# Hypergraph node pass: the subtraction from TensorE's sum in place of a VectorE add, other waits, and two deviations from one variance

## The chip, the cores and the metric

One core of a Trainium2 chip runs one program. The metric is the device time of one execution in microseconds (us). Before the change it is 6285.35 us, the median of 3 runs (6281.74 to 6289.56).

## What is computed

The reference chains four graph layers over 50000 nodes of 256 features (float32) and 25000 edges. Each layer's output is added to its input and normalized per row. The second layer is a hypergraph convolution with a residual and a leaky rectifier:

```python
h = _prelu(_hconv(x, W1, b1, src, dst, n), a)
h = _hconv(h, W2, b2, src, dst, n) + x
return _prelu(h, a)
...
x = _layernorm(x + _L1_gnn_ref(x, ...), axis=-1)
x = _layernorm(x + _L2_gnn_ref(x, ...), axis=-1)
```

With g for the convolved row (or the bias b2, for a node without edges), the row that this case is about is `x + prelu(x + g)`. That is `2x + g + (1-a)*relu(-(x+g))`. It is normalized once and kept. It is also normalized a second time and kept in a second table, from which the next layer's output is later built for nodes without incoming edges.

## The kernel before

The program is a row of stages with a barrier between each two. A stage's own time therefore goes into the total in full. The stage of this case is the hypergraph node pass, `node_pass` with kind "hyper" (lines 1343 to 1705), which runs from about 3453 to 4060 us of the span.

**Tiling.** The rows go in 65 groups of 768 (six tiles of 128 rows, 256 columns each) and one last group of 80 rows. The pass has four buffers each (SL = 4) for x, g_in, idx and res, two for half, and two PSUM sets (`both_ps`: the tensors turn and y, of three banks each, a bank for two tiles). Set g % 2 holds group g.

**What a group g passes through.**

- SP loads x and the gather's row numbers (lines 1428 to 1434). Both wait for `rows_used`, which here is `ready(g - 4)`: the end of the join of the group that had the buffers before.
- ScalarE fills g_in with the bias row (`fill`, lines 1418 to 1423), behind the same wait.
- GpSimd issues six indirect DMAs, one for each tile, that gather the rows over the filled buffer (line 1449). It waits for the load and the fill.
- TensorE forms 2x + g in PSUM (`double_group`, lines 1498 and 1499), for each of the three pairs of tiles one product with twice the identity and one with the identity. Before the first pair it waits for `ready(g - 2)`, the join that last read this PSUM set, and for x and the gathered rows.
- VectorE adds g and x into res (`add`, line 1611, one instruction of 1536 columns, from SBUF alone).
- ScalarE computes relu(-res) into half (`bend`, line 1533).
- VectorE computes half*(1-a) + PSUM into res (`join`, line 1620, three instructions). Its end is `ready(g)`.
- VectorE takes the statistics (1631) and aggregates them (1643). ScalarE takes the root of variance + eps (`root`, 1554). VectorE takes its reciprocal (1637) and the shift (1649). ScalarE normalizes the six tiles (`norm_rows`, 1560) and issues the store (1567).
- For the second normalization VectorE squares the reciprocal (1655) and multiplies by the variance (1660). ScalarE takes the root again (`root_again`, 1537). VectorE takes its reciprocal (1666) and scales the six normalized tiles into `twice` (1674). ScalarE issues the second store (1542).

**What sets the order.** Each engine runs its steps in an order that is written out by hand, group by group, with an offset: (1, add) in iteration i works on group i + 1. On VectorE and ScalarE it is

```python
pipeline(act, SL, (AHEAD, partial(fill, engine=act)), (1, bend), (-1, norm_rows), (0, root),
         (-1, root_again), (-2, store_again))
pipeline(dve, SL, (-1, reciprocals), (1, add), (-1, shifts), (-1, rstd_squared), (0, join),
         (-1, variance_again), (-2, reciprocals_again), (0, statistics), (-2, norm_again),
         (0, aggregate))
```

with AHEAD = 3. An engine runs its queue in order, so a wait holds everything behind it. The same function serves two other passes (kinds "attention" and "root"), whose `add` has the form of line 1607: PSUM plus an SBUF tensor, three instructions of 512 columns.

Of the kernel before, what the change touches and what calls it, by code (L numbers as in the profile page):

```python
# [14 lines left out]
ALU = mybir.AluOpType  # L15
# [6 lines left out]
P = 128  # L22
# [1320 lines left out]
def node_pass(nc, top, k, name, kind, table, ends, sums, default, out, matrix=None, stat_rows=None, again=None, dense=None):  # L1343
# [12 lines left out]
    with ExitStack() as ctx:  # L1356
# [10 lines left out]
        stats, mean_var = sb1("stats", [P, G, 6]), sb("mean_var", [P, G, 2])  # L1367
        std, rstd, shift = sb("std", [P, G]), sb("rstd", [P, G]), sb("shift", [P, G])
        if hyper:
            two_ident, bend_by = sb1("two_ident", [P, P]), sb1("bend_by", [P, 1])  # L1370
            twice, rsq, var2, std2, rstd2 = (sb("twice", [P, G, C]), sb("rsq", [P, G]), sb("var2", [P, G]),
                                             sb("std2", [P, G]), sb("rstd2", [P, G]))
        part, one_col, zero_col = sb("part", [P, 2, C], slots=2), sb1("one_col", [P, 1]), sb1("zero_col", [P, 1])
# [12 lines left out]
        bent = T("bent", 1)  # L1386
        rsquared, var2_ok, rooted2, inverted2 = T("rsquared"), T("var2_ok"), T("rooted2"), T("inverted2")
        scaled2 = T("scaled2")
# [24 lines left out]

        def rows_used(g):

            return (ready.sem, ready.at(g)) if hyper else (added.sem, added.at(g))

        def fill(g, u, turn, parts, tiles, engine):

            engine.wait_ge(*rows_used(g - SL))  # L1420
            src = default[0:parts].unsqueeze(1).to_broadcast([parts, tiles, C])
            copy = engine.copy if hyper else engine.tensor_copy
            copy(g_in[u][0:parts, 0:tiles, :], src).then_inc(filled.sem, 1)

        with nc.Block() as block:
            @block.sync
            def _(sp):
                def group(g, u, turn, parts, tiles):
                    sp.wait_ge(*rows_used(g - SL))
                    sp.dma_start(x[u][0:parts, 0:tiles, :], node_rows(table, g, parts, tiles)).then_inc(loaded[u].sem, 16)  # L1430
                    if dense is None:
                        sp.dma_start(idx[u][0:parts, 0:tiles],
                                     ends[bass.ds(g * (P * G), parts * tiles)].rearrange("(p j) -> p j", j=tiles)
                                     ).then_inc(loaded[u].sem, 16)
                    else:
                        sp.dma_start(g_in[u][0:parts, 0:tiles, :], node_rows(dense, g, parts, tiles)
                                     ).then_inc(loaded[u].sem, 16)
                groups(sp, SL, group)
# [74 lines left out]
            def _(act):  # L1513
# [15 lines left out]
                def bend(g, u, turn, parts, tiles):  # L1529
                    at = (slice(0, parts), slice(0, tiles))  # L1530
                    act.wait_ge(added.sem, added.at(g))
                    act.wait_ge(ready.sem, ready.at(g - 2))
                    act.activation(half[u % 2][at], res[u][at], ACT.Relu, scale=-1.0).then_inc(bent.sem, 1)

                def root_again(g, u, turn, parts, tiles):
                    act.wait_ge(var2_ok.sem, var2_ok.at(g))
                    act.activation(std2[u][0:parts, 0:tiles], var2[u][0:parts, 0:tiles], ACT.Sqrt,
                                   bias=k.eps[0:parts, :]).then_inc(rooted2.sem, 1)

# [12 lines left out]
                def root(g, u, turn, parts, tiles):  # L1552
                    act.wait_ge(aggregated.sem, aggregated.at(g))
                    act.activation(std[u][0:parts, 0:tiles], mean_var[u][0:parts, 0:tiles, 1], ACT.Sqrt,
                                   bias=k.eps[0:parts, :]).then_inc(rooted.sem, 1)
# [15 lines left out]
                elif kind == "hyper":  # L1571
                    pipeline(act, SL, (AHEAD, partial(fill, engine=act)), (1, bend), (-1, norm_rows), (0, root),
                             (-1, root_again), (-2, store_again))
                else:
                    pipeline(act, SL, (1, copy_turned), (0, square))
# [6 lines left out]
            def _(dve):  # L1582
# [4 lines left out]
                if hyper:  # L1587
                    dve.tensor_scalar(two_ident[:], k.ident[:], 2.0, None, ALU.mult)
                    dve.tensor_scalar(bend_by[:], k.slope[:], -1.0, 1.0, ALU.mult, ALU.add)
                dve.memset(one_col[:], 1.0).then_inc(s_set, 1)  # L1590
                dve.wait_ge(s_set, 1)

                def add(g, u, turn, parts, tiles):
                    at = (slice(0, parts), slice(0, tiles))

                    if dense is None:
                        dve.wait_ge(gathered[u].sem,
# [11 lines left out]
                    else:  # L1609
                        dve.wait_ge(loaded[u].sem, loaded[u].at(turn))  # L1610
                        dve.tensor_tensor(res[u][at], g_in[u][at], x[u][at], ALU.add).then_inc(added.sem, PAIRS)

# [21 lines left out]
                def reciprocals(g, u, turn, parts, tiles):  # L1634
                    at = (slice(0, parts), slice(0, tiles))
                    dve.wait_ge(rooted.sem, rooted.at(g))
                    dve.reciprocal(rstd[u][at], std[u][at]).then_inc(inverted.sem, 1)

# [12 lines left out]

                def rstd_squared(g, u, turn, parts, tiles):
                    at = (slice(0, parts), slice(0, tiles))
                    dve.wait_ge(inverted.sem, inverted.at(g, 1))
                    dve.tensor_tensor(rsq[u][at], rstd[u][at], rstd[u][at], ALU.mult).then_inc(rsquared.sem, 1)

                def variance_again(g, u, turn, parts, tiles):
                    at = (slice(0, parts), slice(0, tiles))
                    dve.wait_ge(rsquared.sem, rsquared.at(g))
                    dve.tensor_tensor(var2[u][at], mean_var[u][0:parts, 0:tiles, 1], rsq[u][at], ALU.mult  # L1660
                                      ).then_inc(var2_ok.sem, 1)

                def reciprocals_again(g, u, turn, parts, tiles):
                    at = (slice(0, parts), slice(0, tiles))
                    dve.wait_ge(rooted2.sem, rooted2.at(g))
                    dve.reciprocal(rstd2[u][at], std2[u][at]).then_inc(inverted2.sem, 1)

                def norm_again(g, u, turn, parts, tiles):
                    dve.wait_ge(inverted2.sem, inverted2.at(g))
                    dve.wait_ge(kept.sem, kept.at(g))  # L1670
                    if later(turn):
                        dve.wait_ge(stored2[u].sem, stored2[u].at(turn - 1))
                    for j in range(tiles):
                        ins = dve.tensor_scalar(twice[u][0:parts, j, :], res[u][0:parts, j, :],
                                                rstd2[u][0:parts, j:j + 1], None, ALU.mult)
                    ins.then_inc(scaled2.sem, 1)
# [15 lines left out]
                if hyper:  # L1692
                    pipeline(dve, SL, (-1, reciprocals), (1, add), (-1, shifts), (-1, rstd_squared), (0, join),
                             (-1, variance_again), (-2, reciprocals_again), (0, statistics), (-2, norm_again),
                             (0, aggregate))
                elif dense is not None:
# [616 lines left out]
```

## Time and profile before

| quantity | value |
|---|---|
| median of 3 runs | 6285.35 us |
| the profiled execution's own time | 6301.93 us |
| its span | 6300.2 us |
| busy share of the span: PE, DVE, ACT, POOL | 75%, 75%, 46%, 59% |
| granted TensorE clock, mean of the span | 0.875 |
| mean DMA rate | 196 GB/s |

PE is TensorE's matmuls, PEld its weight loads, DVE is VectorE, ACT is ScalarE, POOL is GpSimd, and SP is the queue that issues loads. L1611 is line 1611 of the kernel. A granted clock of 1.0 is TensorE at 2.4 GHz and 0.5 is 1.2 GHz. The shares are averages over the whole program; what counts for this change is read from the stretches of its own stage. In a row of the timeline an entry such as [1.92 <-DVE node_mean_var L1643] says that the engine sat idle for 1.92 us before the instruction, and what ended that.

### The profile page before, as it was taken

The page shows a single profiled execution, that of the slowest core. Times are in us where ns is not written, and L with a number is a line of the kernel's source. Part 1 is how long each engine was busy: PE and PEld are TensorE (multiplying, and loading weights), DVE is VectorE, ACT ScalarE, POOL GpSimd, SP SyncE. Part 2 cuts the span into 40 slices and gives each one's busy share as a digit, 9 for nine tenths or more (in the row PEclk, how much of TensorE's full clock was granted, in tenths as well). Part 3 has the DMA queues.
Part 4 walks back from the last instruction along what each step waited for, and adds up shares of the span by engine and source line. Part 5 has one row for each costly group of instructions (what it writes and reads, how often), then busy time and mean ns, then how long its engine had stood idle before and what let it go on. Part 6 is the DMA issues. An engine that isn't in the chain of part 4 may idle for free. (4 is left out here: it accounts for less than half of the span.)

```text
span 6300.2 us, 90018 instructions
## 1 busy us (share of the span) xinstructions
PE 4755.4 (75%) x20400; PEld 3091.5 (49%) x20400; DVE 4737.6 (75%) x11014; ACT 2902.9 (46%) x6182; POOL 3702.0 (59%) x3737
## 2 busy tenths in 40 slices
PE   7899945999979978656855777576666488998665
PEld 2444423444448867555744222233333376776555
DVE  8777774766657754696466899798777577999898
ACT  0588831333327753101300677566656432333677
POOL 0466634777750027676766777677887576776000
PEclk9999977999989989757977888798888699999777
DMA  7222214555559977676767788665455476776998
GB/s 312 54 41 41 41 30 114 156 157 149 147 158 360 364 258 229 185 199 186 228 197 224 261 296 303 243 163 141 135 141 142 120 227 213 228 228 204 331 336 298
DMA packets 609068, 1234.88 MB, mean 196 GB/s; under 512 B 178232, under 2 KB 400526, under 8 KB 608940
## 3 DMA queue, kind: packets, MB, share of 16 engines
q1 hardware_dynamic: 268420, 483.94, 27.1%
q10 hardware_dynamic: 186960, 436.48, 18.0%
q0 software_dynamic: 153568, 313.14, 17.6%
q8 instruction: 41, 0.67, 0.0%
q14 instruction: 79, 0.65, 0.0%
HBM read 813.58 MB, written 492.45 MB: 207 GB/s over the span
## 5 line engine op out<-in xcount | busy, mean ns | idle before, releaser
L1449 POOL DMA_INDIRECT node_g<-sums,node_idx x782 | 872.9, 1116 | 278.9 <-issue 230.8
L893 DVE TENSOR_TENSOR_SCAN hyp_acc<-hyp_keep,hyp_acc,hyp_turn 128x512 f32<-128x512 bf16 x392 | 480.2, 1267 | 380.7 <-PE hyp_turn L851 380.7
L832 POOL DMA_INDIRECT hyp_rows<-sums,hyp_meta x588 | 620.0, 1054 | 248.9 <-issue 165.6
L851 PE MATMUL hyp_turn<-ident,hyp_rows 128*128 128x128 f32 x1568 | 269.6, 328 | 379.4 <-DMA hyp_rows<-sums,hyp_meta 321.6
L832 POOL DMA_INDIRECT hyp_rows<-nodes,hyp_meta x196 | 195.6, 998 | 521.6 <-DMA hyp_keep<-keep_dst 464.5
L944 ACT ACTIVATE hyp_res<-hyp_row,hyp_meta 128x256 f32<-128x256 f32 x392 | 164.3, 470 | 703.2 <-PE hyp_row L864 703.2
L851 PEld LDWEIGHTS hyp_turn<-ident,hyp_rows 128*128 128x128 f32 x1568 | 216.2, 168 | 441.2 <-DMA hyp_rows<-sums,hyp_meta 313.8
L1560 ACT ACTIVATE node_res<-node_res,node_shift,node_rstd 128x256 f32<-128x256 f32 (+1 forms) x782 | 397.7, 587 | 70.2 <-DVE node_shift L1649 70.2
L864 PE MATMUL hyp_row<-w_W,hyp_acc 128*128 128x256 f32 x1568 | 363.4, 386 | 0.0
L1481 PE MATMUL node_y<-w_Ws,node_x_T 128*128 128x256 f32 x1564 | 349.3, 380 | 0.3 <-DVE node_res L1607 0.3
L1481 PE MATMUL node_y<-wT_W_root,node_x_T 128*128 128x256 f32 x1564 | 348.7, 379 | 0.8 <-DVE node_res L1607 0.8
L1777 POOL DMA_INDIRECT gat_src_rows<-nodes,gat_meta x196 | 263.7, 1346 | 94.6 <-issue 58.9
L864 PEld LDWEIGHTS hyp_row<-w_W,hyp_acc 128*128 128x128 f32 x1568 | 297.2, 195 | 38.2
L1481 PEld LDWEIGHTS node_y<-w_Ws,node_x_T 128*128 128x128 f32 x1564 | 292.4, 190 | 37.9 <-DVE node_res L1607 0.7
L1481 PEld LDWEIGHTS node_y<-wT_W_root,node_x_T 128*128 128x128 f32 x1564 | 291.8, 190 | 39.0 <-DVE node_res L1607 1.9
L1607 DVE TENSOR_TENSOR node_res<-node_y,node_g 128x512 f32<-128x512 f32 x392 | 251.6, 683 | 47.7 <-PE node_y L1481 28.8
L2120 PE MATMUL final_turn<-ident,final_y 128*128 128x128 f32 (+1 forms) x782 | 159.4, 375 | 168.3 <-ACT final_z_T L2212 144.0
L1031 POOL DMA_INDIRECT att_src_rows<-in_x_dram,att_meta x196 | 236.5, 1206 | 63.0 <-issue 57.7
L558 POOL DMA_INDIRECT records_dst<-rec_dst,rank_dst x196 | 194.4, 992 | 131.1 <-POOL rank_src L554 130.0
L1631 DVE BATCH_NORM_STATS2 node_stats<-node_res 128x6 f32<-128x256 f32 (+1 forms) x782 | 265.7, 409 | 0.1
L1777 POOL DMA_INDIRECT gat_dst_rows<-nodes,gat_meta x196 | 230.6, 1176 | 59.8 <-issue 58.8
L1549 ACT ACTIVATE node_half<-node_res 128x1536 f32<-128x1536 f32 x66 | 96.9, 1468 | 355.7 <-DVE node_res L1607 355.7
(381 smaller groups left out, 13792.7 us busy)
## 6 DMA issues: line engine op xcount, KB each, us to landing
sums<-hyp_res ACTq DMA_DIRECT2D x196, 512.0 KB
nodes<-node_res ACTq DMA_DIRECT2D x130, 768.0 KB, 4.4
node_x<-nodes SPq DMA_DIRECT2D x130, 768.0 KB
att_spread<-expo SPq DMA_DIRECT2D x392, 128.0 KB
gat_spread<-expo SPq DMA_DIRECT2D x196, 256.0 KB, 5.1
delta<-fill_rows ACTq DMA_DIRECT2D x65, 768.0 KB
node_x<-in_x_dram SPq DMA_DIRECT2D x65, 768.0 KB
node_g<-delta SPq DMA_DIRECT2D x65, 768.0 KB
```

Of the source, the lines that this page charges most:

```text
L558: pool.indirect_dma_start(out=k.records[f], out_offset=bass.IndirectOffsetOnAxis(ap=rank[u][f][:, 0:1], axis=0), in_=rec[u][f][:], in_offs ...
L832: pool.indirect_dma_start(out=rows[u][:, t, :], out_offset=None, in_=table, in_offset=bass.IndirectOffsetOnAxis(ap=meta[u][:, IDX + t:IDX ...
L851: ins = pe.transpose(turn_ps[u % WB][:, h, t * P:(t + 1) * P], rows[u][:, t, h * P:(h + 1) * P], k.ident[:])
L864: ins = pe.matmul(row_ps[u % WB][:, t, :], acc[u][:, h, at], matrix[:, h, :], start=(h == 0), stop=(h == H - 1))
L893: dve.tensor_tensor_scan(acc[u][:, h, :], keep[u][:], turn_ps[u % WB][:, h, :], acc[(u - 1) % SL][:, h, CH - 1:CH], ALU.mult, ALU.add).the ...
L1031: pool.indirect_dma_start(out=rows[:, t, :], out_offset=None, in_=table, in_offset=bass.IndirectOffsetOnAxis(ap=at[:, column + t:column + ...
L1449: pool.indirect_dma_start(out=g_in[u][0:parts, j, :], out_offset=None, in_=sums, in_offset=bass.IndirectOffsetOnAxis(ap=idx[u][0:parts, j: ...
L1481: ins = pe.matmul(y_ps[n][0:parts, j % 2, :], x_T[u % 2][:, n, j % 2, h * P:h * P + parts], matrix[:, h, :], start=(h == 0), stop=(h == H ...
L1560: ins = act.activation(res[u][0:parts, j, :], res[u][0:parts, j, :], ACT.Identity, bias=shift[u][0:parts, j:j + 1], scale=rstd[u][0:parts, ...
L1607: dve.tensor_tensor(res[u][0:parts, 2 * n:2 * n + w, :], y_ps[n][0:parts, 0:w, :], g_in[u][0:parts, 2 * n:2 * n + w, :], ALU.add).then_inc ...
L1631: ins = dve.bn_stats(stats[0:parts, j, :], res[u][0:parts, j, :])
L1777: pool.indirect_dma_start(out=rows[:, t, :], out_offset=None, in_=table, in_offset=bass.IndirectOffsetOnAxis(ap=at[:, column + t:column + ...
```

## The change

In the hypergraph node pass alone:

- The add becomes a subtraction. VectorE computes x - (2x + g) = -(x + g), in three instructions of 512 columns, each behind the pair of TensorE's sum that it reads from PSUM. ScalarE's rectifier loses its factor of -1.
- The fill of g_in waits for TensorE's sum of group g - 4 (`mapped`), no longer for the join. The loads of x and of the row numbers wait for the subtraction of group g - 4 (`added`), no longer for the join.
- Both deviations come from one variance. ScalarE takes two roots in one step, sqrt(var*(1 + eps) + eps*eps) and then sqrt(var + eps). VectorE takes the reciprocal of both in one instruction of 12 columns and multiplies one deviation with the other's reciprocal (`ratios`) for the second scaling. The steps `rstd_squared`, `variance_again`, `root_again` and `reciprocals_again` go away.

```diff
         def fill(g, u, turn, parts, tiles, engine):
-            engine.wait_ge(*rows_used(g - SL))
+            if hyper:
+                engine.wait_ge(mapped.sem, mapped.at(g - SL))
+            else:
+                engine.wait_ge(added.sem, added.at(g - SL))
...
                 def group(g, u, turn, parts, tiles):
-                    sp.wait_ge(*rows_used(g - SL))
+                    sp.wait_ge(added.sem, added.at(g - SL))
...
-                    act.activation(half[u % 2][at], res[u][at], ACT.Relu, scale=-1.0).then_inc(bent.sem, 1)
-
-                def root_again(g, u, turn, parts, tiles):
-                    act.wait_ge(var2_ok.sem, var2_ok.at(g))
-                    act.activation(std2[u][0:parts, 0:tiles], var2[u][0:parts, 0:tiles], ACT.Sqrt,
-                                   bias=k.eps[0:parts, :]).then_inc(rooted2.sem, 1)
+                    act.activation(half[u % 2][at], res[u][at], ACT.Relu).then_inc(bent.sem, 1)
...
                 def root(g, u, turn, parts, tiles):
                     act.wait_ge(aggregated.sem, aggregated.at(g))
+                    if hyper:
+                        act.activation(stds[u][0:parts, 1, 0:tiles], mean_var[u][0:parts, 0:tiles, 1], ACT.Sqrt,
+                                       bias=eps_squared[0:parts, :], scale=1.0 + EPS)
                     act.activation(std[u][0:parts, 0:tiles], mean_var[u][0:parts, 0:tiles, 1], ACT.Sqrt,
                                    bias=k.eps[0:parts, :]).then_inc(rooted.sem, 1)
...
                     pipeline(act, SL, (AHEAD, partial(fill, engine=act)), (1, bend), (-1, norm_rows), (0, root),
-                             (-1, root_again), (-2, store_again))
+                             (-2, store_again))
...
+                    dve.memset(eps_squared[:], EPS * EPS)
...
-                    if dense is None:
+                    if hyper:
+                        dve.wait_ge(loaded[u].sem, loaded[u].at(turn))
+                    elif dense is None:
...
-                        dve.wait_ge(loaded[u].sem, loaded[u].at(turn))
-                        dve.tensor_tensor(res[u][at], g_in[u][at], x[u][at], ALU.add).then_inc(added.sem, PAIRS)
+                        for n in range(npairs(tiles)):
+                            w = len(pair_tiles(n, tiles))
+                            dve.wait_ge(mapped.sem, mapped.at(g, n + 1))
+                            ins = dve.tensor_tensor(res[u][0:parts, 2 * n:2 * n + w, :], x[u][0:parts, 2 * n:2 * n + w, :],
+                                                    both_ps[u % 2][n][0:parts, 0:w, :], ALU.subtract)
+                        ins.then_inc(added.sem, PAIRS)
...
                 def reciprocals(g, u, turn, parts, tiles):
                     at = (slice(0, parts), slice(0, tiles))
                     dve.wait_ge(rooted.sem, rooted.at(g))
-                    dve.reciprocal(rstd[u][at], std[u][at]).then_inc(inverted.sem, 1)
+                    if hyper:
+                        both = (slice(0, parts), slice(0, 2), slice(0, tiles))
+                        dve.reciprocal(rstds[u][both], stds[u][both]).then_inc(inverted.sem, 1)
+                    else:
+                        dve.reciprocal(rstd[u][at], std[u][at]).then_inc(inverted.sem, 1)
...
-                def rstd_squared(g, u, turn, parts, tiles):
-                    at = (slice(0, parts), slice(0, tiles))
+                def ratios(g, u, turn, parts, tiles):
+
                     dve.wait_ge(inverted.sem, inverted.at(g, 1))
-                    dve.tensor_tensor(rsq[u][at], rstd[u][at], rstd[u][at], ALU.mult).then_inc(rsquared.sem, 1)
-
-                def variance_again(g, u, turn, parts, tiles):
...
-                def reciprocals_again(g, u, turn, parts, tiles):
...
+                    dve.tensor_tensor(ratio[u][0:parts, 0:tiles], std[u][0:parts, 0:tiles], rstds[u][0:parts, 1, 0:tiles],
+                                      ALU.mult).then_inc(related.sem, 1)
...
                 def norm_again(g, u, turn, parts, tiles):
-                    dve.wait_ge(inverted2.sem, inverted2.at(g))
+                    dve.wait_ge(related.sem, related.at(g))
...
-                                                rstd2[u][0:parts, j:j + 1], None, ALU.mult)
+                                                ratio[u][0:parts, j:j + 1], None, ALU.mult)
...
-                    pipeline(dve, SL, (-1, reciprocals), (1, add), (-1, shifts), (-1, rstd_squared), (0, join),
-                             (-1, variance_again), (-2, reciprocals_again), (0, statistics), (-2, norm_again),
-                             (0, aggregate))
+                    pipeline(dve, SL, (-1, reciprocals), (1, add), (-1, shifts), (-1, ratios), (0, join), (0, statistics),
+                             (-2, norm_again), (0, aggregate))
```

## Rows read from the trace of the kernel before

**Rows 1.** Two stretches of the stage: us, busy us of each engine, PEclk, DMA share, GB/s
```profile
3500.00:3780.00 280.00, 198.88 (x375) 79.43 (x373) 259.45 (x848) 197.38 (x310) 222.38 (x189) 0.88 0.81 299
3800.00:4030.00 230.00, 170.12 (x324) 68.61 (x322) 218.13 (x707) 166.21 (x262) 181.83 (x159) 0.88 0.82 303
```
**Rows 2.** Timeline of VectorE's period: start us, us, engine, line, op, [idle before <-releaser]
```profile
3869.04 0.19 DVE L1637 RECIPROCAL node_rstd<-node_std 128x6 f32<-128x6 f32 x1 [0.37 <-ACT node_std L1554]
3869.42 1.76 DVE L1611 TENSOR_TENSOR node_res<-node_g,node_x 128x1536 f32<-128x1536 f32 x1 [0.20 <-issue]
3869.46 1.47 ACT L1423 COPY node_g<-row_b 128x1536 f32<-128x1536 f32 x1 [0.27 <-issue]
...
3871.10 0.16 DVE L1649 SCALAR_TENSOR_TENSOR node_shift<-node_mean_var,node_rstd 128x6 f32<-128x6 f32 x1
...
3871.25 2.06 DVE L1620 SCALAR_TENSOR_TENSOR node_res<-node_half,node_bend_by,node_turn 128x512 f32<-128x512 f32 x3
...
3873.30 0.18 DVE L1666 RECIPROCAL node_rstd<-node_std 128x6 f32<-128x6 f32 x1
3873.40 2.02 DVE L1631 BATCH_NORM_STATS2 node_stats<-node_res 128x6 f32<-128x256 f32 x6
...
3875.33 1.78 DVE L1674 TENSOR_SCALAR node_twice<-node_res,node_rstd 128x256 f32<-128x256 f32 x6
...
3877.04 0.50 DVE L1643 BATCH_NORM_AGGREGATE node_mean_var<-node_stats 128x2 f32<-128x6 f32 x6
...
3877.57 0.30 ACT L1554 ACTIVATE node_std<-node_mean_var,eps 128x6 f32<-128x6 f32 x1 [1.92 <-DVE node_mean_var L1643]
...
3877.77 0.28 ACT L1537 ACTIVATE node_std<-node_var,eps 128x6 f32<-128x6 f32 x1
3877.90 0.19 DVE L1637 RECIPROCAL node_rstd<-node_std 128x6 f32<-128x6 f32 x1 [0.37 <-ACT node_std L1554]
...
3886.55 0.19 DVE L1637 RECIPROCAL node_rstd<-node_std 128x6 f32<-128x6 f32 x1 [0.37 <-ACT node_std L1554]
```
**Rows 3.** Timeline of POOL around the add of rows 2
```profile
3870.01 2.04 POOL L1449 DMA_INDIRECT node_g<-sums,node_idx  x1 [0.30 <-issue]
...
3872.36 1.00 POOL L1449 DMA_INDIRECT node_g<-sums,node_idx  x1 [0.30 <-issue]
```
**Rows 4.** Timeline of the last node pass: an add that reads PSUM, and POOL
```profile
5503.39 1.88 DVE L1607 TENSOR_TENSOR node_res<-node_y,node_g 128x512 f32<-128x512 f32 x3
...
5504.57 1.00 POOL L1449 DMA_INDIRECT node_g<-sums,node_idx  x1 [0.31 <-issue]
```
**Rows 5.** Timeline of TensorE: first and last row of two groups, of six each
```profile
3709.37 1.43 PE L1498 MATMUL node_y<-node_x,node_two_ident 128*128 128x512 f32 x2 [3.36 <-DMA node_g<-sums,node_idx]
...
3715.43 1.02 PE L1499 MATMUL node_y<-node_g,ident 128*128 128x512 f32 x2
...
3718.09 1.12 PE L1498 MATMUL node_turn<-node_x,node_two_ident 128*128 128x512 f32 x2 [1.64 <-DMA node_g<-sums,node_idx]
...
3722.49 1.02 PE L1499 MATMUL node_turn<-node_g,ident 128*128 128x512 f32 x2
```
**Rows 6.** Timeline of the stage's start and end: first groups, last joins
```profile
3464.70 1.00 POOL L1449 DMA_INDIRECT node_g<-sums,node_idx  x1 [0.30 <-issue]
...
3467.38 2.04 PE L1498 MATMUL node_turn<-node_x,node_two_ident 128*128 128x512 f32 x2 [20.89 <-DMA node_g<-sums,node_idx]
...
3473.57 1.02 PE L1499 MATMUL node_turn<-node_g,ident 128*128 128x512 f32 x2
...
3475.58 1.80 DVE L1611 TENSOR_TENSOR node_res<-node_g,node_x 128x1536 f32<-128x1536 f32 x1 [6.37 <-DMA node_g<-sums,node_idx]
...
3477.31 2.05 DVE L1620 SCALAR_TENSOR_TENSOR node_res<-node_half,node_bend_by,node_turn 128x512 f32<-128x512 f32 x3
...
4039.54 0.66 PE L1498 MATMUL node_y<-node_x,node_two_ident 80*80 80x256 f32 x2 [1.67 <-DVE node_res L1620]
...
4044.61 2.05 DVE L1620 SCALAR_TENSOR_TENSOR node_res<-node_half,node_bend_by,node_turn 128x512 f32<-128x512 f32 x3
```

More of the change, by code:

```diff
@@ L1367, in node_pass @@
         stats, mean_var = sb1("stats", [P, G, 6]), sb("mean_var", [P, G, 2])
-        std, rstd, shift = sb("std", [P, G]), sb("rstd", [P, G]), sb("shift", [P, G])
-        if hyper:
+        shift = sb("shift", [P, G])
+        if not hyper:
+            std, rstd = sb("std", [P, G]), sb("rstd", [P, G])
+        else:
             two_ident, bend_by = sb1("two_ident", [P, P]), sb1("bend_by", [P, 1])
-            twice, rsq, var2, std2, rstd2 = (sb("twice", [P, G, C]), sb("rsq", [P, G]), sb("var2", [P, G]),
-                                             sb("std2", [P, G]), sb("rstd2", [P, G]))
+            twice, ratio, eps_squared = sb("twice", [P, G, C]), sb("ratio", [P, G]), sb1("eps_squared", [P, 1])
+            stds, rstds = sb("stds", [P, 2, G]), sb("rstds", [P, 2, G])
+            std, rstd = [t[:, 0, :] for t in stds], [t[:, 0, :] for t in rstds]
         part, one_col, zero_col = sb("part", [P, 2, C], slots=2), sb1("one_col", [P, 1]), sb1("zero_col", [P, 1])
@@ L1386, in node_pass @@
         bent = T("bent", 1)
-        rsquared, var2_ok, rooted2, inverted2 = T("rsquared"), T("var2_ok"), T("rooted2"), T("inverted2")
+        related = T("related")
         scaled2 = T("scaled2")
@@ L1412, in pair_tiles @@
             return range(2 * n, min(2 * n + 2, tiles))
-        def rows_used(g):
-            return (ready.sem, ready.at(g)) if hyper else (added.sem, added.at(g))
         def fill(g, u, turn, parts, tiles, engine):
-            engine.wait_ge(*rows_used(g - SL))
+            if hyper:
+                engine.wait_ge(mapped.sem, mapped.at(g - SL))
+            else:
+                engine.wait_ge(added.sem, added.at(g - SL))
             src = default[0:parts].unsqueeze(1).to_broadcast([parts, tiles, C])
@@ L1636, in reciprocals @@
                     dve.wait_ge(rooted.sem, rooted.at(g))
-                    dve.reciprocal(rstd[u][at], std[u][at]).then_inc(inverted.sem, 1)
+                    if hyper:
+                        both = (slice(0, parts), slice(0, 2), slice(0, tiles))
+                        dve.reciprocal(rstds[u][both], stds[u][both]).then_inc(inverted.sem, 1)
+                    else:
+                        dve.reciprocal(rstd[u][at], std[u][at]).then_inc(inverted.sem, 1)
                 def aggregate(g, u, turn, parts, tiles):
@@ L1650, in shifts @@
                                              ALU.mult, ALU.mult).then_inc(inverted.sem, 1)
-                def rstd_squared(g, u, turn, parts, tiles):
-                    at = (slice(0, parts), slice(0, tiles))
+                def ratios(g, u, turn, parts, tiles):
                     dve.wait_ge(inverted.sem, inverted.at(g, 1))
-                    dve.tensor_tensor(rsq[u][at], rstd[u][at], rstd[u][at], ALU.mult).then_inc(rsquared.sem, 1)
-                def variance_again(g, u, turn, parts, tiles):
[L1658 to L1661, printed above, removed]
-                def reciprocals_again(g, u, turn, parts, tiles):
-                    at = (slice(0, parts), slice(0, tiles))
-                    dve.wait_ge(rooted2.sem, rooted2.at(g))
-                    dve.reciprocal(rstd2[u][at], std2[u][at]).then_inc(inverted2.sem, 1)
+                    dve.tensor_tensor(ratio[u][0:parts, 0:tiles], std[u][0:parts, 0:tiles], rstds[u][0:parts, 1, 0:tiles],
+                                      ALU.mult).then_inc(related.sem, 1)
                 def norm_again(g, u, turn, parts, tiles):
-                    dve.wait_ge(inverted2.sem, inverted2.at(g))
+                    dve.wait_ge(related.sem, related.at(g))
                     dve.wait_ge(kept.sem, kept.at(g))
```

## The prediction

> **What bounds the kernel now.** I read four views in this order: the busy times of the stage's stretches, then VectorE's timeline over one period, then GpSimd's and TensorE's beside it, then the stage's first and last groups.
>
> In the stretches VectorE is the fullest engine (218 of 230 us busy, 95%, in the second), TensorE and ScalarE have a quarter to spare, and the DMA share is 0.82 [rows 1]. VectorE's period shows what fills it. Between two reciprocals lie 8.86 us in one group and 8.65 in the next, 8.76 as a mean. In one of them stand the add (1.76), the join (2.06), the statistics (2.02), the second scaling (1.78), the aggregation (0.50) and a gap of 0.37, in which ScalarE takes the root [rows 2]. So in this half of the stage VectorE's own order is the bound, and one gap in it is the round trip to ScalarE.
>
> GpSimd is the second bound and nearly equal. One gather takes 1.00 us with 0.30 between two, but the one beside the add takes 2.04 [rows 3]. Its end comes 0.87 us after the add's end, so it stands while the add runs. Six gathers are 6 x 1.30 + 1.04 = 8.84 us. The whole stage runs from the join at 3477.31 to that at 4044.61, 64 periods of 8.864 us, together 567.3 [rows 6]. Both engines explain it.
>
> **The subtraction reads PSUM.** Three instructions of 512 columns of that form take 1.88 us in the last node pass [rows 4], against 1.76 now: +0.12 a group. The bounds are 0 and +0.3, the fixed part of two more instructions and a little.
>
> The Trainium skill, page "VectorE: DVE Perf Modes", section "The TRN2 errata", gives a fixed 58 cycles for an instruction from SBUF and 120 for one from PSUM, plus one a column, at 0.96 GHz. By it the three would take 1.98 us and the one 1.66, +0.31. The measured 1.88 decides; by the page's figures the forecast would rise by some 3 us.
>
> **The roots and the small steps.** The second root moves ahead of the one that VectorE waits for. The second of two such roots starts 0.20 us after the first [rows 2]: +0.20 in the gap, bounds 0.1 and 0.3. The reciprocal of 12 columns in place of 6 costs +0.03, my share of its 0.19; bounds 0 and 0.19. The variance step and the second reciprocal lay between join and statistics. That gap is 0.09 us and won't vanish, as the statistics wait for the join: -0.06, bounds 0 and -0.09. The squaring gives its place to the ratio: 0. Removing ScalarE's second root behind the first gains nothing, as ScalarE idles 1.92 us a period before the first root [rows 2]. The factor of -1 costs nothing either way, and the memset of one column runs once.
>
> Sum on VectorE: 0.12 + 0.20 + 0.03 - 0.06 = +0.29, so its own period becomes 8.76 + 0.29 = **9.05 us**.
>
> **The fill and the loads.** The fill comes right behind the roots on ScalarE and already finds its group joined, since the fill of group g follows the roots of g - 4: nothing is gained. What is queued behind its wait is the rectifier and the normalization, and the sum it waits for is older still. SP's two loads of a group go out about one period earlier, from the same queue and with nothing else in it. GpSimd doesn't wait for them now, as it goes from gather to gather with 0.30 between [rows 3]: nothing is gained. The cover is gone only if they collide with stores, below.
>
> GpSimd itself loses its 2.04: beside the three-instruction form that reads PSUM, a gather takes 1.00 [rows 4]. It then needs 7.8 us a group and runs ahead until a fill holds it. Counted from the end of a join, the roots come at about 4.3, the fill ends at about 6.3, six gathers end at 14.1, and the last lands 1.7 us after its end (3464.70 + 1.00 to TensorE's start at 3467.38 [rows 6]), at 15.8. TensorE wants them two periods after that join, at 18.1 or later. So the gathered rows no longer end a wait.
>
> **The wait that takes its place.** Today the add runs beside TensorE's sum of the same group. Now each third of the subtraction waits for its pair, and on VectorE the join of the group before, the statistics and everything else are queued behind. TensorE can't be early: it writes the PSUM set that the join two groups back reads, and one of its starts is released by just that join [rows 6]. So from join to join a second chain runs: TensorE's sum, the last third of the subtraction (1.88 for three, the last 0.68), the join (2.06), and about 0.13 for hand-overs (0.03 each in rows 2, here taken as 0.04).
>
> TensorE's sum has two lengths. From 3709.37 to 3716.45 it takes 7.08 us, from 3718.09 to 3723.51 it takes 5.42 [rows 5]. The long one is 1.66 us longer, as 3.3 us of it at 1.2 GHz in place of 2.4 would make it. The stretch's mean clock of 0.88 [rows 1] says the same: 0.24 of the time at the low level is 2.1 us a group, so up to 0.64 of the groups are long ones. The chain is then 0.13 + 7.08 + 0.68 + 2.06 = **9.95 us** with a long sum and 8.29 with a short one. In a short group VectorE's 9.05 holds, in a long one the chain's 9.95. The first and second third don't wait: they are wanted at some 5.1 and 5.7 after the join, and the second pair is done by 7.08 - 1.8 = 5.3, plus a hand-over.
>
> How many will be long? The long sum in rows 5 came after 3.36 us without work, the short one after 1.64. With TensorE started by the join, the idle stretch is 9.05 - 5.42 = 3.6 after a short sum and 9.95 - 7.08 = 2.9 after a long one. Both are nearer to 3.36 than to 1.64. I take three in four, between half and all. Period: 0.75 x 9.95 + 0.25 x 9.05 = 9.73 us.
>
> **Start and end.** The first sum ran from 3467.38 to 3474.59, and the second gather landed at 3475.58 [rows 6]. The first join now waits for the second sum (5.42) and 0.68, so it starts at about 3481.5 in place of 3477.31: +4. At the end some short steps go and one root comes: 0.
>
> **Sum.** 64 x 9.73 = 622.7, less 567.3, is +55.4; with the start +59. Against the profiled execution's 6301.93 (a span of 6300.2 and 1.7 around it) that is 6361. The median of the runs is 16.6 lower, so 6285.35 + 59 = **6344 us**. Its own range: half of the sums long gives 9.50, +45, 6330; all long gives 9.95, +74, 6359.
>
> **The rivals.** The limit for "same" is 0.2%, or 12.6 us, which is about what a measurement here can tell from none.
>
> - *The clock stays high.* TensorE, started in a fixed rhythm, makes short sums only. Then VectorE's 9.05 holds: 64 x 9.05 - 567.3 + 4 = +16, 6301. For it: sums as short as 5.42 are in the trace. Against it: none of the idle stretches ahead would be as short as 1.64. Half of this case lies within the limit.
> - *GpSimd was the bound (faster).* The 1.04 us beside the add is what paced the stage, VectorE's gap and waits shrink once the gathers are early, and VectorE runs at its busy time: 0.95 x 8.76 = 8.3, with the longer subtraction less the small steps 8.35. 64 x 8.35 - 567.3 + 4 = -29, 6256. It decides if VectorE's own order can be run through in under 8.8. For it: 8.84 of GpSimd equals the period. Against it: in the second half VectorE waits for no gather and still needs 8.65 to 8.86, and the gap for the root grows. The Trainium skill, page "SBUF — State Buffer", section "Who interferes with whom", says that a VectorE instruction with two SBUF inputs contends with a GpSimd instruction that reads SBUF, and one with at most one doesn't. By that rule GpSimd's stall goes in full; the trace agrees (2.04 against 1.00).
> - *Both prices too high.* The second root hides in the gap, the PSUM form costs nothing more and the sums are short: 64 x 8.76 - 567.3 + 4 = -3, 6282. That the waits change nothing is this case too.
> - *The loads collide.* Issued earlier, the 768 KB load shares the 0.82-busy DMA engines with both stores of the group, and gathers land past 18.1. The slack of 2.3 us would have to be used up; each 0.5 us beyond it is 32 us, so 6376 or more.
>
> **Chances.** Forecast 0.76, clock high 0.10, prices too high 0.06, faster 0.05, loads 0.03. The range reaches from 6300 (all short sums) to 6362 (all long, with some 3 us for the unknown hand-overs); outside lie the faster case, the no-cost case, the loads and a part of the clock case, some 0.18. Faster by over 0.2%: 0.06. Within: 0.12. Slower: 0.82.
>
> **What would show it.** Right: VectorE idle before the third part of the subtraction, put down to TensorE's sum, 0.6 to 0.9 us in the long groups and none in the short; TensorE's starts released by the join; joins 9.05 or 9.95 apart; no gather over 1.1 us; GpSimd idle behind fills; a gap before the reciprocal of 0.57; the first join near 3481 if the stage starts as before. Wrong: TensorE's starts released by gathers, a mean clock above 0.95 in the stage, joins under 8.9 apart, or a gap before the reciprocal that stayed at 0.37.

## The result, and the profile after

The changed kernel takes 6367.35 us (median of 4 runs, 6352.98 to 6372.40), the kernel before 6286.94. The ratio is 1.0125, with a 95% interval from 1.0107 to 1.0144: 80 us slower. The forecast had the direction and the mechanism, and 59 us; 6367 lies above its range.

The profiled execution took 6352.98 us, the fastest of its four, while that of before took 6301.93, 15 us above its median. So the two spans differ by 51 us only. The stage tells more: from SP's first load to the first load of the next stage, and from join to join. Timeline of the changed kernel at the stage's two ends:

```profile
3442.31 0.34 SPq L1432 DMA_DIRECT2D node_x<-nodes  x1
...
3470.77 2.06 DVE L1627 SCALAR_TENSOR_TENSOR node_res<-node_half,node_bend_by,node_turn 128x512 f32<-128x512 f32 x3
...
4111.47 2.05 DVE L1627 SCALAR_TENSOR_TENSOR node_res<-node_half,node_bend_by,node_turn 128x512 f32<-128x512 f32 x3
...
4131.41 0.35 SPq L1807 DMA_DIRECT2D gat_meta<-meta_dst  x1
```

The stage lasts 689.1 us. The same two loads of before, from its timeline:

```profile
3452.83 0.34 SPq L1430 DMA_DIRECT2D node_x<-nodes  x1
...
4064.35 0.35 SPq L1807 DMA_DIRECT2D gat_meta<-meta_dst  x1
```

They are 611.5 us apart: +77.6, so nearly all of the 80 us. The 64 periods from join to join take 640.7 us against 567.3 [rows 6], 10.01 us each. That is +73.4. The first join comes 28.5 us after the first load, where it came after 24.5: +4.0.

One period of the changed kernel, from its timeline (columns as in rows 2):

```profile
3710.93 2.06 DVE L1627 SCALAR_TENSOR_TENSOR node_res<-node_half,node_bend_by,node_turn 128x512 f32<-128x512 f32 x3
...
3713.04 1.52 PE L1500 MATMUL node_turn<-node_x,node_two_ident 128*128 128x512 f32 x2 [2.97 <-DVE node_res L1627]
...
3717.10 0.30 ACT L1552 ACTIVATE node_stds<-node_mean_var,node_eps_squared 128x6 f32<-128x6 f32 x1 [1.70 <-DVE node_mean_var L1654]
...
3717.30 0.28 ACT L1554 ACTIVATE node_stds<-node_mean_var,eps 128x6 f32<-128x6 f32 x1
...
3717.62 0.23 DVE L1646 RECIPROCAL node_rstds<-node_stds 128x12 f32<-128x12 f32 x1 [0.56 <-ACT node_stds L1554]
...
3717.81 1.35 DVE L1616 TENSOR_TENSOR node_res<-node_x,node_turn 128x512 f32<-128x512 f32 x2
...
3719.13 1.02 PE L1501 MATMUL node_turn<-node_g,ident 128*128 128x512 f32 x2
...
3720.00 1.00 POOL L1451 DMA_INDIRECT node_g<-sums,node_idx  x1 [2.43 <-ACT node_g L1425]
3720.26 0.69 DVE L1616 TENSOR_TENSOR node_res<-node_x,node_turn 128x512 f32<-128x512 f32 x1 [1.10 <-PE node_turn L1501]
```

TensorE starts when the join ends (3712.99), works until 3720.15, and the third part of the subtraction starts 0.11 us later, after 1.10 us of waiting. The gap ahead of the reciprocal is 0.56, where it was 0.37 [rows 2]. GpSimd waits for the fill, and a gather takes 1.00.

Busy times of the stretch from 3500 to 3800 us in the changed kernel (columns as in rows 1):

```profile
3500.00:3800.00 300.00, 210.09 (x358) 82.91 (x359) 251.27 (x807) 190.28 (x300) 184.73 (x179) 0.84 0.73 265
```

Its waits from 3460 to 4120 us (engine and line, what it waited for: us in total, times, longest):

```profile
POOL node_g L1451 <- ACT node_g L1425: 139.1, 57, 4.4
...
PE node_turn L1500 <- DVE node_res L1627: 101.4, 32, 3.7
PE node_y L1500 <- DVE node_res L1627: 96.3, 32, 3.4
...
DVE node_res L1616 <- PE node_turn L1501: 59.5, 41, 17.7
...
DVE node_res L1616 <- PE node_y L1501: 29.5, 29, 1.6
```

VectorE is down to 84% busy and the granted clock to 0.84. All but two of TensorE's starts are released by a join, not by gathers as in rows 5. VectorE waits 89 us for TensorE's sums, some 24 of them while the first two sums are formed. After that the third part of the subtraction waits 0.9 to 1.1 us in most groups.

### The profile page after: what moved, and what is told of

It reads as the page before. It is cut to its first block and busy times, and to the rows that moved or that the text cites. A ratio compares the mean times of both kernels' runs of the same rounds, so it can differ in the third digit from the quotient of the medians.

```text
span 6351.2 us, 90020 instructions
## 1 busy us (share of the span) xinstructions
PE 4784.4 (75%) x20400; PEld 3096.7 (49%) x20400; DVE 4745.6 (75%) x11013; ACT 2902.7 (46%) x6182; POOL 3625.5 (57%) x3737
## 3 DMA queue, kind: packets, MB, share of 16 engines
q10 hardware_dynamic: 186960, 436.48, 18.1%
## 5 line engine op out<-in xcount | busy, mean ns | idle before, releaser
L1451 POOL DMA_INDIRECT node_g<-sums,node_idx x782 | 820.4, 1049 | 404.7 <-issue 219.9
L1793 POOL DMA_INDIRECT nodes<-gat_dst_rows,gat_meta x196 | 209.8, 1071 | 78.1 <-issue 54.3
```

Source lines behind the costliest of these rows:

```text
L1451: pool.indirect_dma_start(out=g_in[u][0:parts, j, :], out_offset=None, in_=sums, in_offset=bass.IndirectOffsetOnAxis(ap=idx[u][0:parts, j: ...
L1793: pool.indirect_dma_start(out=out, out_offset=bass.IndirectOffsetOnAxis(ap=meta[u][:, PUT + t:PUT + t + 1], axis=0), in_=dst_rows[u][:, t, ...
```

## The experiments

Each ratio is to the kernel before, run beside that experiment (medians from 6282 to 6291). "Stage" is from SP's first load of the stage to the next stage's first load; 611.5 us before, 689.1 with the change.

**e1: the deviations alone.** The changed kernel with the add, its factor of -1 and all waits of before.

```diff
-                    act.activation(half[u % 2][at], res[u][at], ACT.Relu).then_inc(bent.sem, 1)
+                    act.activation(half[u % 2][at], res[u][at], ACT.Relu, scale=-1.0).then_inc(bent.sem, 1)
...
-                            ins = dve.tensor_tensor(res[u][0:parts, 2 * n:2 * n + w, :], x[u][0:parts, 2 * n:2 * n + w, :],
-                                                    both_ps[u % 2][n][0:parts, 0:w, :], ALU.subtract)
-                        ins.then_inc(added.sem, PAIRS)
+                        dve.wait_ge(loaded[u].sem, loaded[u].at(turn))
+                        dve.tensor_tensor(res[u][at], g_in[u][at], x[u][at], ALU.add).then_inc(added.sem, PAIRS)
```

> The kernel before with only the two deviations from one variance; the add stays an add from SBUF and the waits are those of before. Theory (the new chain from join to join through TensorE's sum costs all but a little of the 80 us): there is no such chain here, so only VectorE's own order is longer, by the second root ahead of the reciprocal and the wider reciprocal: the gap before the reciprocal 0.56 us in place of 0.37, joins some 8.95 apart where they were 8.76, and the whole 4 to 12 us slower than before. Rival (the round trip to ScalarE is what slowed the kernel, since it lies in the period of the fullest engine): half of the 80 us or more, 6325 or later.

6289.57 us against 6286.94, ratio 1.0009 (0.9997 to 1.0020); stage 616.2, +4.7. The gap is the expected one, from its timeline:

```profile
3904.55 0.23 DVE L1640 RECIPROCAL node_rstds<-node_stds 128x12 f32<-128x12 f32 x1 [0.56 <-ACT node_stds L1554]
```

The interval leaves 0 open, but excludes anything near 40 us. The joins are 8.94 apart on average, where they were 8.86. The round trip isn't what slowed the kernel.

**e2: the subtraction and the waits alone.** The kernel before with the new `add`, `fill` and load waits; the second deviation as before.

> The kernel before with only the subtraction from TensorE's sum and its waits (the waits of the fill and of the loads too); the second deviation comes from the squared reciprocal as before. Theory: the chain TensorE's sum, last third of the subtraction, join is the bound and doesn't hold the roots, so joins stay 10.1 us apart with a long sum and the kernel takes what the change takes, 6360 to 6372. Only periods with a short sum get shorter. Rival (the steps add up on VectorE): 9 to 15 us faster than the change.

6367.32 us, ratio 1.0127 (1.0107 to 1.0147); stage 686.1. The subtraction with its waits is the whole effect, and the second root, hidden in long periods, adds nothing.

**e3: the fill and the loads wait for the join again.**

```diff
-                engine.wait_ge(mapped.sem, mapped.at(g - SL))
+                engine.wait_ge(ready.sem, ready.at(g - SL))
...
-                    sp.wait_ge(added.sem, added.at(g - SL))
+                    sp.wait_ge(*((ready.sem, ready.at(g - SL)) if hyper else (added.sem, added.at(g - SL))))
```

> The changed kernel with the fill and SP's loads waiting for the join again. Theory: neither ends a wait on the chain, as the gathered rows land before TensorE is released by the join, so the time is that of the change within 5 us. GpSimd's idle time stands behind fills in both. Rival (the earlier loads collide with the stores, or the earlier fill disturbs VectorE): 10 us or more faster than the change.

6364.17 us, 3 us from the change, ratio 1.0123 (1.0102 to 1.0144). The two moved waits neither help nor hurt by more than the runs can tell.

**e4: TensorE kept busy.** Behind each sum, products of zeros into an unread bank:

```diff
+                    for _ in range(3):
+                        pe.matmul(stat_ps[:, :], k.ident[:], part[0][:].rearrange("p s f -> p (s f)"), start=True, stop=True)
```

> The changed kernel with three products of zeros behind each of TensorE's sums, into a PSUM bank that nothing reads; they fill some 2.6 us of the 3 us in which TensorE waits for the join. Theory (a sum is long because TensorE starts it at 1.2 GHz after its idle stretch): the granted clock in the stage goes to nearly 1.0, every sum takes 5.4 us, VectorE's own order of 9.0 us is the bound, and the whole takes about 65 us less than the change, some 6300. Rival (the sum is long because it runs beside VectorE's and ScalarE's work on PSUM or because of how the trace models it): sums stay at 7.1 us or grow by the added products, and the time stays at 6367 or rises.

6322.28 us, 45 us less than the change, ratio 1.0051 (1.0031 to 1.0071); stage 647.2. Its stretch from 3500 to 4080 us, and rows of its timeline:

```profile
3500.00:4080.00 580.00, 498.02 (x1101) 207.72 (x1099) 517.32 (x1674) 389.92 (x618) 365.81 (x356) 0.98 0.77 279
```
```profile
3707.86 2.06 DVE L1629 SCALAR_TENSOR_TENSOR node_res<-node_half,node_bend_by,node_y 128x512 f32<-128x512 f32 x3
...
3711.92 1.65 DVE L1677 TENSOR_SCALAR node_twice<-node_res,node_ratio 128x256 f32<-128x256 f32 x6
...
3712.03 1.66 POOL L1451 DMA_INDIRECT node_g<-sums,node_idx  x1 [0.30 <-issue]
...
3715.30 1.00 POOL L1451 DMA_INDIRECT node_g<-sums,node_idx  x1 [0.31 <-issue]
...
3716.96 2.05 DVE L1629 SCALAR_TENSOR_TENSOR node_res<-node_half,node_bend_by,node_turn 128x512 f32<-128x512 f32 x3
...
3719.67 1.13 PE L1500 MATMUL node_turn<-node_x,node_two_ident 128*128 128x512 f32 x2 [1.05 <-DMA node_g<-sums,node_idx]
```

The clock goes from 0.84 to 0.98 though TensorE has more work, and 58 of the 65 sums take 5.3 to 5.4 us. So sums were long because TensorE started them at 1.2 GHz. The time misses the expectation by 20 us: most joins are 9.0 us apart, but some 9.5 to 13.4, and the mean is 9.3. That shows a second limit. In the last row TensorE starts 0.66 us after the join's end (3719.01), released by gathered rows. The last of their six gathers ended at 3716.30, so they took 3.4 us to land, not the 1.7 of the stage's start [rows 6]. One of the six stood beside the second scaling and took 1.66 us instead of 1.00.

**e5: the join ahead of the subtraction.**

```diff
-                    pipeline(act, SL, (AHEAD, partial(fill, engine=act)), (1, bend), (-1, norm_rows), (0, root),
+                    pipeline(act, SL, (AHEAD, partial(fill, engine=act)), (-1, norm_rows), (1, bend), (0, root),
...
-                    pipeline(dve, SL, (-1, reciprocals), (1, add), (-1, shifts), (-1, ratios), (0, join), (0, statistics),
+                    pipeline(dve, SL, (-1, reciprocals), (0, join), (-1, shifts), (-1, ratios), (1, add), (0, statistics),
```

> The changed kernel with VectorE's join ahead of the subtraction of the next group (and ScalarE's normalization ahead of its rectifier); nothing is left out. Theory: the subtraction of group i + 1 now comes a join later and after the join that released TensorE one period before, so no wait for TensorE's sum is left, whatever its length, though the mean clock stays low. VectorE's own order is the bound: joins 9.0 us apart, the gap before the reciprocal still 0.56, and the whole 60 to 75 us faster than the change, 6290 to 6305. Rival (reading PSUM and SBUF together is what slows the third subtraction, or the gathers come late): VectorE still waits about 1 us a group, 6340 or later.

6307.42 us, 60 us less than the change with the same work, ratio 1.0031 (1.0017 to 1.0045); stage 631.8, just above the expected 6290 to 6305. The mean clock is still 0.87, and 35 of the 65 sums are still long, as many as before the change. Yet VectorE waits for sums only 25 us in all, so it is the wait that the order removes. The joins are 9.2 apart on average, not 9.0: gathered rows come late again.

```profile
PE node_y L1500 <- DMA node_g<-sums,node_idx: 76.8, 27, 6.2
PE node_turn L1500 <- DMA node_g<-sums,node_idx: 76.0, 27, 5.3
...
DVE node_res L1616 <- PE node_turn L1501: 14.4, 19, 1.1
...
DVE node_res L1616 <- PE node_y L1501: 10.5, 12, 1.2
```

These are its waits from 3500 to 4020 us.

**e6: and ahead of the reciprocals.** The join covers the roots; ScalarE's order is the change's.

```diff
-                    pipeline(dve, SL, (-1, reciprocals), (1, add), (-1, shifts), (-1, ratios), (0, join), (0, statistics),
+                    pipeline(dve, SL, (0, join), (-1, reciprocals), (1, add), (-1, shifts), (-1, ratios), (0, statistics),
```

> The changed kernel with VectorE's join ahead of both the reciprocals and the subtraction, so that the join runs while ScalarE takes the roots; nothing is left out. Theory: the gap of 0.56 us a group goes and the time is 9.0 - 0.55 = 8.45 us from join to join, some 27 us under the kernel before, 6255 to 6270, with GpSimd needing only 7.8. Rival (GpSimd's gathers, landing late behind a fill that follows the roots, hold TensorE and so the subtraction, as 14 starts did in the kernel with TensorE kept busy): joins 8.7 to 9.0 apart, 6275 to 6300, with VectorE idle before the subtraction.

6324.01 us, ratio 1.0060 (1.0037 to 1.0083): slower than e5, and above even the rival's 6300. The theory failed. Its timeline shows why:

```profile
3702.05 2.04 DVE L1627 SCALAR_TENSOR_TENSOR node_res<-node_half,node_bend_by,node_turn 128x512 f32<-128x512 f32 x3
...
3709.97 2.04 DVE L1627 SCALAR_TENSOR_TENSOR node_res<-node_half,node_bend_by,node_y 128x512 f32<-128x512 f32 x3
...
3710.27 2.04 PE L1500 MATMUL node_turn<-node_x,node_two_ident 128*128 128x512 f32 x2 [8.64 <-DMA node_g<-sums,node_idx]
...
3714.06 0.69 DVE L1616 TENSOR_TENSOR node_res<-node_x,node_turn 128x512 f32<-128x512 f32 x1 [1.91 <-PE node_turn L1501]
...
3717.00 0.69 DVE L1616 TENSOR_TENSOR node_res<-node_x,node_turn 128x512 f32<-128x512 f32 x1 [2.25 <-PE node_turn L1501]
...
3718.79 0.69 DVE L1616 TENSOR_TENSOR node_res<-node_x,node_turn 128x512 f32<-128x512 f32 x1 [1.10 <-PE node_turn L1501]
```

VectorE runs some groups in 7.92 us, and the gathers fall behind, as each group's stand behind a fill that follows the roots (from 3500 to 3940 us GpSimd idles 74 us behind fills). Then TensorE waits 8.64 us for rows, starts at the low clock, and all three parts of the subtraction wait. Such groups take 11 to 13.7 us.

**e7: the kernel before, its add ahead of the reciprocal,** and with a wait for `scaled2` in the add, which the new order needs.

```diff
+                    if hyper and later(turn):
+                        dve.wait_ge(scaled2.sem, scaled2.at(g - SL))
...
-                    pipeline(dve, SL, (-1, reciprocals), (1, add), (-1, shifts), (-1, rstd_squared), (0, join),
-                             (-1, variance_again), (-2, reciprocals_again), (0, statistics), (-2, norm_again),
+                    pipeline(dve, SL, (1, add), (-1, reciprocals), (0, join), (-1, shifts), (-1, rstd_squared),
+                             (0, statistics), (-1, variance_again), (-2, reciprocals_again), (-2, norm_again),
```

> The kernel before with its add ahead of the reciprocal, so that the add runs while ScalarE takes the root; nothing is left out. It tells whether VectorE alone was the bound before. Theory (GpSimd was the second bound at 8.84 us a group, as each add stops one gather for about 1 us): joins stay 8.8 us apart, VectorE waits some 0.4 us a group for gathered rows, and the time falls by 0 to 6 us. Rival (VectorE alone was the bound): joins 8.4 apart and 25 to 30 us less.

6281.57 us, ratio 0.9996 (0.9978 to 1.0014); stage 612.8. Hiding the round trip gave nothing: the joins are 8.87 apart on average. From 3500 to 3940 us GpSimd idles for nothing but the 0.30 between two gathers, and VectorE waits 13.5 us for gathered rows. So GpSimd was an equal bound.

**e8: e6 with the fill one group further ahead,** between `norm_rows` and `root`.

```diff
-                    pipeline(act, SL, (AHEAD, partial(fill, engine=act)), (1, bend), (-1, norm_rows), (0, root),
+                    pipeline(act, SL, (1, bend), (-1, norm_rows), (SL, partial(fill, engine=act)), (0, root),
```

> As the kernel with the join ahead of reciprocals and subtraction, and with ScalarE's fill one group further ahead, into the 1.8 us that ScalarE idles ahead of the roots; nothing is left out. Theory: gathers start some 2 us earlier, so if late gathers held the other kernel, this one is faster by what they held, and runs at VectorE's 8.4 to 8.45 us a group: 6255 to 6270. Rival (gathers held nothing there): the same time as the other within 5 us.

6302.37 us, ratio 1.0033 (1.0020 to 1.0046). It is 22 us faster than e6, so late gathers did hold that kernel, but the joins are 9.2 apart. The fill now stands ahead of the roots, and VectorE's wait ahead of the reciprocal is up to 1.0 us. The expected 6255 to 6270 were missed.

**e9: e6 with six buffers.**

```diff
-    SL = 4
+    SL = 6 if kind == "hyper" else 4
```

> The kernel with the join ahead of reciprocals and subtraction, with six buffers in place of four for x, g, res and twice in this pass (the fill five groups ahead); nothing is left out. In the four-buffer kernel, runs of groups 7.9 us apart ended in groups of 12 us, in which TensorE waited up to 9 us for gathered rows. Theory (the fill, tied to the roots three groups ahead, starts the gathers too late for VectorE's short period): with six buffers the gathers are two groups earlier, no wait for them is left, and GpSimd's own 7.8 to 8.3 us a group is the bound: 30 to 45 us under the kernel before, 6237 to 6255. Rival (the DMA engines, at a share of 0.78 to 0.85, land the rows late whatever the lead): joins 9.0 or more apart and TensorE's starts still put down to gathers, 6290 or later.

6232.66 us, ratio 0.9924 (0.9902 to 0.9947): 58 us under the kernel before by the medians, 48 by the ratio, more than the 30 to 45 expected. The stage lasts 560.4 us. Its stretch from 3500 to 3940 us:

```profile
3500.00:3940.00 440.00, 330.35 (x658) 133.41 (x657) 436.88 (x1472) 348.85 (x545) 339.30 (x331) 0.91 0.94 332
```

VectorE is 99% busy, the joins lie 7.9 to 8.1 apart, and the DMA share is 0.94. So the bound is VectorE's own order, not GpSimd as the theory had it. This is a version that beats both kernels.

**e10: the changed kernel with six buffers,** by the same line.

> The changed kernel, its order as it is, with six buffers in place of four for x, g, res and twice in this pass. Theory (the bound is the chain from join to join through TensorE's sum, in which no buffer and no gather takes part): the time of the change within 6 us, joins 10.1 apart. Rival (four buffers hold the loads and gathers back there as well): 20 us or more faster than the change.

6365.35 us, ratio 1.0122 (1.0105 to 1.0139), joins 10.1 apart. More buffers don't help a chain in which none takes part.

**e11: e7 with six buffers,** by the same line.

> The kernel before, its add from SBUF ahead of the reciprocal, with six buffers in place of four in this pass. It tells what the subtraction that reads PSUM is worth once order and buffers are right. Theory (the add from two SBUF tensors stops one gather for 1 us a group, so GpSimd needs 8.84 us whatever the buffers): joins 8.8 to 8.9 apart and the time within 8 us of the kernel before; the kernel with six buffers, join first and the subtraction is then 40 us or more faster than this one. Rival (order and buffers alone gave the gain): 6240 to 6260.

6275.30 us (6253.62 to 6298.43, 10 runs), ratio 0.9993 (0.9973 to 1.0012), 43 us above e9 by the ratios. By the time the theory holds (4 us from the kernel before by the ratio, 10 by the medians); by the profile its "whatever the buffers" doesn't. That execution took 6260.56, its stage 582.0, and after the first 15 groups the gathers were stopped for less, from its timeline:

```profile
3704.46 1.00 POOL L1449 DMA_INDIRECT node_g<-sums,node_idx  x1 [0.30 <-issue]
3704.61 1.72 DVE L1613 TENSOR_TENSOR node_res<-node_g,node_x 128x1536 f32<-128x1536 f32 x1
...
3705.76 1.44 POOL L1449 DMA_INDIRECT node_g<-sums,node_idx  x1 [0.30 <-issue]
```

A gather that begins ahead of the add isn't stopped. The next begins 1.15 us into it and ends 0.87 us after the add, the same 0.87 as in rows 2 and 3, so it loses 0.44 and not 1.04. The period was 8.26. GpSimd needs 6 x 1.30 + 0.44 = 8.24 for it, but VectorE is full as well, busy for 298 of the 300 us from 3660 on. In e9 it is full at a period of 7.98, without the steps that the two deviations save. So the 43 us between e9 and e11 aren't GpSimd's alone; how they divide wasn't measured. That the spread of the ten runs comes from this phase is likely and wasn't shown, as there is one profile.

## Why the prediction was right or wrong

- *The new chain*: right. TensorE released by the join, the third part of the subtraction waiting, 4.0 us more at the start, and the earlier waits worth nothing (e3, e10) are as forecast. e2 puts the effect on the subtraction, e5 takes 60 us back by order alone.
- *The length of the chain*: the failed step, as a term mis-sized. With a long sum it was put at 9.95 us. It is 7.11 + 0.11 + 0.76 + 2.11 = 10.09, from TensorE's start at 3713.04 to its next at 3723.13. The hand-overs were taken from those between ScalarE and VectorE (0.03 each); the one from TensorE costs 0.11. The last subtraction and the join start 0.76 apart, not 0.68, as the shift and the ratio stand between them on VectorE. And after every fourth join TensorE starts 0.24 us behind its end, not 0.05. The long periods average 10.12 us, and over the 48 forecast that is 8 us.
- *Sums that were longer still*: left out. The prediction knew two lengths. In the changed kernel five sums took 8.4 to 8.5 us, with joins 11.4 to 11.6 apart. The trace of before has four of 8.3 to 8.5. First and last row of such a sum and the start of the next, of the changed kernel, then first and last row of one of before:

```profile
4055.77 2.07 PE L1500 MATMUL node_turn<-node_x,node_two_ident 128*128 128x512 f32 x2 [3.75 <-DVE node_res L1627]
...
4063.14 1.02 PE L1501 MATMUL node_turn<-node_g,ident 128*128 128x512 f32 x2
4067.14 1.12 PE L1500 MATMUL node_y<-node_x,node_two_ident 128*128 128x512 f32 x2 [2.97 <-DVE node_res L1627]
```
```profile
3919.09 2.04 PE L1498 MATMUL node_y<-node_x,node_two_ident 128*128 128x512 f32 x2 [3.64 <-DMA node_g<-sums,node_idx]
...
3926.41 1.02 PE L1499 MATMUL node_y<-node_g,ident 128*128 128x512 f32 x2
```

  Each of the five follows a short sum, behind which TensorE idles 3.6 to 3.8 us. A short period and such a long one together take 20.4 us, more than two of 10.12, so the short sum gave nothing back. The five cost some 7 us.
- *The share of long sums*: too low. Three in four were taken; it is 55 of 65, the five included. After idle stretches of 2.9 to 3.2 us 46 of 54 sums were long. The larger share costs some 6 us.
- *The three together*: 21 us on the forecast 55.4 for the 64 periods. The periods with a short sum (8.8 to 9.1) and the first and last (8.42 and 7.36) take back 3, which gives the measured 73.4. With the start the stage is 77.6 longer and the medians 80; the last 3 us are not traced. Of the 21, 15 are length and 6 are count.
- *The top of the range*: it was "all long" at 9.95 plus 3 us. At the measured 10.09 all long would be 64 x 10.09 - 567.3 + 4 = +82. The range bounded the count of long sums and left 3 us for their length, so it ended 5 us too low.
- *VectorE's own terms*: right. Gap 0.56 against 0.57, reciprocal 0.23 against 0.22, period with a short sum 8.92 on average against 9.05. e1 has the roots and small steps at 3 to 6 us. In the later half of its stage the period rises by 0.20, from 8.75 to 8.95, where these terms sum to 0.17; in the earlier half, where VectorE had waited for gathered rows, it stays at 8.96.
- *"The gathered rows no longer end a wait"*: right for the change, but for a wrong reason. The landing was taken from the stage's quiet start, 1.7 us; it is 3.4 in e4, and a gather beside the second scaling can take 0.66 more. From the join that is 14.1 + 0.66 + 3.4 = 18.2, and TensorE wants the rows at 18.1. At 10.1 us a group there is slack, at 9.0 it is gone (e4, e5).
- *GpSimd's release*: right beside the subtraction, where a gather takes 1.00 us. The Trainium skill, page "SBUF — State Buffer", section "Who interferes with whom", has an add from two SBUF tensors contend with GpSimd's reads, and an instruction with at most one SBUF input not, unless it runs in a 2-port mode, which a `tensor_scalar` can enter. The trace agrees for the add and the subtraction. "No gather over 1.1 us" failed: in the changed kernel 23 gathers took 1.12 to 1.69 us, all beside the second scaling, a `tensor_scalar` from SBUF; in which mode it ran no row shows. The release was worth nothing in the change. How large its part is in the 43 us between e9 and e11 is open.
- *The wait ahead of the third part*: 1.10 us in most long groups, not 0.6 to 0.9, as the chain was longer; none in the short ones but the first (0.91).

## What to carry to other kernels

When an operand moves from SBUF to PSUM, follow the PSUM set around: who releases it, what is formed in it, who reads it, and whether the reader stands ahead of the releaser in its queue. Here the same work with the join ahead of the subtraction is 60 us faster, and with the roots covered and six buffers it is some 130 us faster. Where such a chain itself leaves TensorE idle in every period, look for its longest sums in the trace and let them set the top of the range: here TensorE idled some 3 us a period, 55 of 65 sums were long, and five were longer than the two lengths reckoned with.

## What the runs showed of the hardware

- Three unused products of zeros a group raised the mean granted clock from 0.84 to 0.98 and shortened most sums from 7.1 to 5.4 us (58 of 65 are short in e4, 10 in the change).
- How long an add from two SBUF tensors stops a gather hangs on when the gather begins: 1.04 us in rows 3, 0.44 in e11, ending 0.87 us after the add in both.
- The second scaling, which reads one SBUF tensor, stops gathers too: 1.66 us in the rows of e4, ending 0.12 us after it.
- A shorter order on VectorE made a kernel slower (e6, 17 us above e5): it used up the lead of the gathers, and TensorE, idle for 8.64 us, came back at the low clock.
